# Attention row sums from ones beside the values, re-laid through memory; key projection one quarter earlier in a turn

**Profile.** How to read it: one execution, slowest core, us unless ns; L and a number is a source line. 1 busy time by engine, 2 the same in 40 slices (tenths; PEclk the granted TensorE clock), 3 DMA queues, 4 the chain that set the end, 5 groups by cost and what they waited for, 6 DMA issues and landing times. The chain is left out here.

```text
span 2890.1 us, 72535 instructions
## 1 busy us (share of the span) xinstructions
PE 2407.0 (83%) x27250; PEld 1745.9 (60%) x27250; DVE 1629.4 (56%) x4320; ACT 1379.1 (48%) x2075; POOL 978.4 (34%) x1061
## 2 busy tenths in 40 slices
PE   4788786789996899989999995999868888259993
PEld 2455454479984555557777773666535555159892
DVE  3789998534443677732222224888857888413333
ACT  2555553323332566645445453666646666124441
POOL 4446775634442211100000000122111355734445
PEclk8998887889997999989999997999979999579996
DMA  3101111156663221100000001111111112157667
GB/s 108 24 23 38 39 42 34 56 187 206 211 197 104 76 55 51 44 9 0 0 0 0 0 0 44 42 42 42 38 34 28 40 54 53 51 162 218 216 225 228
DMA packets 142850, 218.34 MB, mean 76 GB/s; under 512 B 27049, under 2 KB 93873, under 8 KB 142066
## 3 DMA queue, kind: packets, MB, share of 16 engines
q1 hardware_dynamic: 96386, 89.98, 12.0%
q10 hardware_dynamic: 28944, 89.19, 9.4%
q0 software_dynamic: 17280, 35.95, 3.6%
HBM read 156.03 MB, written 43.35 MB: 69 GB/s over the span
## 5 line engine op out<-in xcount | busy, mean ns | idle before, releaser
L1676 DVE TENSOR_REDUCE mx<-psS 128x16 f32<-128x1024 f32 x264 | 322.3, 1221 | 162.6 <-PE psS L1202 161.4
L684 POOL DMA_INDIRECT yg<-ysb,yidx x284 | 275.6, 970 | 355.4 <-DVE ysb L2130 163.7
L796 ACT ACTIVATE work<-psT 128x1024 f32<-128x1024 f32 x260 | 266.0, 1023 | 253.9 <-PE psT L1211 252.2
L1202 PE MATMUL psS<-kexp,qT 64*64 64x512 f32 x2112 | 295.2, 628 | 61.2 <-DMA kexp<-kT 49.5
L790 ACT ACTIVATE work<-work 128x1024 f32<-128x1024 f32 x264 | 278.2, 1054 | 141.6 <-DVE work L1678 134.6
L483 POOL TENSOR_TENSOR ve<-mv,eps 128x4 f32<-128x4 f32 x85 | 17.1, 201 | 927.5 <-DVE mv L1652 927.1
L1678 DVE TENSOR_TENSOR work<-psS,mx 128x1024 f32<-128x1024 f32 x264 | 323.2, 1224 | 9.0
L1211 PEld LDWEIGHTS psT<-ident,work 128*128 128x128 f32 x2080 | 245.3, 148 | 126.3 <-issue 69.3
L1211 PE MATMUL psT<-ident,work 128*128 128x128 f32 x2080 | 294.8, 287 | 2.2 <-ACT work L796 1.6
L1535 PEld LDWEIGHTS psY<-w_ffn,work 128*128 128x128 f32 x1988 | 244.6, 192 | 11.1 <-issue 2.1
L1535 PE MATMUL psY<-w_ffn,work 128*128 128x128 f32 x1988 | 245.6, 275 | 2.8 <-DVE ysb L2133 1.6
(11 more groups left out here) (265 smaller groups left out, 4659.5 us busy)
## 6 DMA issues: line engine op xcount, KB each, us to landing
w_ffn<-in_wmoe ACTq DMA_DIRECT2D x71, 578.0 KB, 3.9
w_ffn<-in_wmoe ACTq DMA_DIRECT2D x71, 576.0 KB, 3.8
ctxT<-in_ctxT SPq DMA_DIRECT2D x76, 256.0 KB, 2.7
xin<-xg SPq DMA_DIRECT2D x142, 132.0 KB
kexp<-kT SPq DMA_DIRECT2D x1152, 16.0 KB
gio<-yg SPq DMA_DIRECT2D x16, 512.0 KB, 4.0
work<-yg SPq DMA_DIRECT2D x16, 512.0 KB, 6.4
m_int<-in_mask_bk SPq DMA_DIRECT2D x36, 128.0 KB, 3.1
```

Of the source, the lines that this page charges most:

```text
L684: e.indirect_dma_start(out=yg, out_offset=bass.IndirectOffsetOnAxis(ap=yidx[:, b, t:t + 1], axis=0), in_=ysb[:, b, t, :], in_offset=None, ...
L796: e.activation(pT[:, s % 2, :], psT[:, :], ACT.Copy).then_inc(pt_ok, 1)
L1202: m = e.matmul(psS[64 * half:64 * half + 64, 512 * k:512 * k + 512], qT[64 * k:64 * k + 64, b, c:c + SEQ], kexp[64 * k:64 * k + 64, b, :, ...
L1676: e.tensor_reduce(mx[:, :], src, AX, ALU.max).then_inc(s_max, 1)
```

**Old kernel.**

| | before |
|---|---|
| time, median of 3 (range) | 2889.3 us (2884.36 to 2890.73) |
| profiled execution: time; span | 2891.95 us; 2890.1 us |
| TensorE busy over the span | 2407.0 us (83%) |
| VectorE busy | 1629.4 us (56%) |
| ScalarE busy | 1379.1 us (48%) |
| GpSimd busy | 978.4 us (34%) |
| granted TensorE clock, mean | 0.918 |
| TensorE busy, 1000 to 1200 us (layer 1's attention) | 47.1 to 48.0 us in each 50 |
| VectorE busy, 250 to 450 us (layer 0's attention) | 44.5 to 47.3 us in each 50 |

**Task.**

```python
H, DH = 16, 8                                  # heads, head width
h = layernorm(x)                               # [8192, 128]
q, k, v = h @ Wq, ctx @ Wk, ctx @ Wv           # layer 0: rotary on k and v
s = (q_h @ k_h.T) / sqrt(DH)                   # per sequence and head, 64 x 64
p = exp(s - max(s)); p = p / sum(p)            # masked in layers 1 and 2
x = x + tanh(g) * (concat_h(p @ v_h) @ Wo + bo)
...
# behind the attentions: layer 0 mixture of experts, layer 1 dense experts,
# layer 2 a quantised linear layer, layer 3 mixture of experts
```

**Patch.** A value block of 32 columns now holds the values of two heads (16 columns, as before block-diagonal over the two sequences of a tile) and 16 columns of ones in the same pattern, so one product gives both the weighted values and the row sums. `psO` then holds two tiles instead of four: ScalarE copies it to SBUF after quarters 1 and 3 (`heads_out`) and stores the chunk to device memory; SyncE loads it back in the order of heads, row sums first, then values (`heads_in`). The reciprocals and the multiplication of a chunk move to quarter 2 of the next turn. The separate products with ones, the reduction of layer 0 and its turned reciprocals go. The value projection of layers 1 to 3 uses `psY`; the key projection moves from quarter 2 to quarter 1.

```diff
+    rawd = nc.dram_tensor("rawd", (2, 2, P, CW), F32, kind="Internal").ap()
 ...
-        ones2 = sb("ones2", [P, 2, 32])
+        raw = sb("raw", [P, 2, CW])
+        vsum = sb("vsum", [P, 2, CW])
 ...
 # SyncE
+                def heads_in(i, u):
+                    b = u % 2
+                    e_ = 16 * (lay * (CHUNKS // 2) + u // 2 + 1)
+                    sp.wait_ge(raw_st[b], e_ if i is None else i * 16 + e_)
+                    src = rawd[b].rearrange("h (c v j) n -> (h c) v j n", c=4, v=2)
+                    for v in (1, 0):
+                        sp.dma_start(vsum[:, v, :], src[:, v, :, :]).then_inc(raw_ld, 16)
 ...
                 def turn(i, u):
+                    if i is not None or u > 0:
+                        heads_in(i, u - 1)
                     ctx_load(i, u + 3)
 ...
 # GpSimd, layer 0
-                    behind_weighing(u, 2)
                     if lay == 0:
                         rope_k(None, u + 2)
+                    behind_weighing(u, 2)
 ...
 # ScalarE
+            def heads_out(lay, i, u, h):
+                e.wait_ge(pv_ps, val(i, u, LT, K0 + lay * TILES + 2 * h + 2))
 ...
+                e.activation(raw[:, :, 2 * P * h:2 * P * h + 2 * P], psO[:, :].rearrange("p (a n) -> p a n", a=2), ACT.Copy)\
+                    .then_inc(raw_ok, 1)
+                if h == 1:
+                    e.wait_ge(raw_ok, val(i, u, 2, lay * 2 * CHUNKS + 2))
+                    e.wait_ge(at_sb, val(i, u, 1, K0 + lay * CHUNKS))
+                    e.dma_start(rawd[u % 2].rearrange("h p n -> p h n"), raw[:, :, :]).then_inc(raw_st[u % 2], 16)
 ...
             def inverse(lay, i, u):
-                if lay in SUMS:
 ...
-                e.wait_ge(pv_ps, val(i, u, LT, K0 + lay * TILES + LT))
+                e.wait_ge(raw_ld, val(i, u, 32, 32 * (lay * CHUNKS + 1)))
                 e.wait_ge(at_sb, val(i, u, 1, K0 + lay * CHUNKS))
-                e.activation(rden[:, :], psY[:, :], ACT.Ln).then_inc(ln_d, 1)
+                e.activation(rden[:, :], vsum[:, 1, :], ACT.Ln).then_inc(ln_d, 1)
 ...
-            def reciprocals(lay, i, u):
 ...
 # ScalarE, a turn
+                        if s == 2 and (i is not None or u > 0):
+                            inverse(lay, i, u - 1)
                         p_high(lay, i, *ahead(u, s, 1))
                         exps(lay, i, *ahead(u, s, 2))
                         if s == 0:
                             v_out(lay, i, u + 1)
-                        if s == 2:
+                        if s == 1:
                             k_out(lay, i, u + 2)
-                    inverse(lay, i, u)
+                        if s % 2 == 1:
+                            heads_out(lay, i, u, s // 2)
 ...
 # TensorE
             def v_proj(lay, i, u):
 ...
-                            m = e.matmul((psY if j else psQ)[64 * par:64 * par + 64, t * SEQ:(t + 1) * SEQ], ctxT[:, u % 2, t * SEQ:(t + 1) * SEQ],
+                            m = e.matmul((psY if j or lay else psQ)[64 * par:64 * par + 64, t * SEQ:(t + 1) * SEQ], ctxT[:, u % 2, t * SEQ:(t + 1) * SEQ],
 ...
             def weigh(lay, i, u, s):
                 if s == 0:
                     v_ready(e, lay, i, u)
-                    e.wait_ge(at_sb, val(i, u, 1, lay * CHUNKS + K0))
+                if s % 2 == 0 and (i is not None or lay + u + s > 0):
+                    e.wait_ge(raw_ok, val(i, u, 2, lay * 2 * CHUNKS + s // 2))
                 e.wait_ge(pt_ok, val(i, u, LT, lay * NT + s + 1 + K0))
                 for half in range(2):
                     for hi in range(2):
                         for c in range(4):
                             at = (c + 4 * hi) * P + 64 * half
-                            m = e.matmul(psO[32 * c:32 * c + 32, s * P + 64 * half:s * P + 64 * half + 64],
-                                         v2[:, b, 2 * s + half, 64 * c + 16 * hi:64 * c + 16 * hi + 32],
-                                         pT[:, s % 2, at:at + 64], start=(hi == 0), stop=(hi == 1))
-                for hi in range(0 if lay in SUMS else 2):
-                    for c in range(4):
-                        at = (c + 4 * hi) * P
-                        m = e.matmul(psY[32 * c:32 * c + 32, s * P:(s + 1) * P], ones2[:, hi, :], pT[:, s % 2, at:at + P],
-                                     start=(hi == 0), stop=(hi == 1))
+                            to = hi * 2 * P + s % 2 * P + 64 * half
+                            m = e.matmul(psO[32 * c:32 * c + 32, to:to + 64],
+                                         v2[:, b, 2 * s + half, 64 * c + 32 * hi:64 * c + 32 * hi + 32],
+                                         pT[:, s % 2, at:at + 64], start=True, stop=True)
                 m.then_inc(pv_ps, 1)
-            def turn_rec(lay, i, u):
 ...
-                        if s == 2:
+                        if s == 1:
                             k_proj(lay, i, u + 2)
 ...
 # VectorE
-            def sums(lay, i, u, s):
 ...
             def normalise(lay, i, u):
                 e.wait_ge(y_ps, val(i, u, 1, K0 + lay * CHUNKS))
-                if lay in SUMS:
-                    e.wait_ge(pv_ps, val(i, u, LT, K0 + lay * TILES + LT))
+                e.wait_ge(raw_ld, val(i, u, 32, 32 * (lay * CHUNKS + 1)))
                 e.wait_ge(rd_ok, val(i, u, 1, lay * CHUNKS + 1))
-                e.tensor_tensor(aT[:, :], psO[:, :], rden[:, :], ALU.mult).then_inc(at_sb, 1)
+                e.tensor_tensor(aT[:, :], vsum[:, 0, :], rden[:, :], ALU.mult).then_inc(at_sb, 1)
 ...
-                    normalise(lay, i, u)
+                        if s == 2 and (i is not None or u > 0):
+                            normalise(lay, i, u - 1)
```

More of the change, by code:

```diff
@@ L40 @@
 N_CONST = 19
-N_INIT = 17
+N_INIT = 16
 RSTEPS = {1: 13}
@@ L269, in qbase @@
             return NP * sum(QUSES[:lay]) + (lay + 1 if lay else 0)
-        def sum_base(lay):
-            return CHUNKS * sum(n in SUMS for n in range(lay))
         def ahead(u, s, by):
@@ L389, in attention @@
                     y_load(None, 2)
[L390 to L395, removed]
+                turn(None, 0)
+                turn(None, 1)
+                with sp.Fori(0, (CHUNKS - 6) // 2) as i:
+                    turn(i, 2)
+                    turn(i, 3)
+                for u in range(CHUNKS - 4, CHUNKS):
+                    turn(None, u)
+                heads_in(None, CHUNKS - 1)
                 sp.wait_ge(kexp_in, 16 * H * NK * (lay + 1))
@@ L468, in _ @@
                 fill(v2[:, b, :, :], 0.0)
[L470 to L475, removed]
+            e.wait_ge(init, 11)
+            for b in range(2):
+                for par in range(2):
+                    fill(v2[64 * par:64 * par + 64, b, :, :].rearrange("p t (x y) -> p (t x) y", y=32)
+                         [:, :, 16 + DH * par:16 + DH * par + DH], 1.0)
+            e.wait_ge(init, 15)
             e.drain().then_inc(init, 1)
@@ L796, in p_high @@
                 e.activation(pT[:, s % 2, :], psT[:, :], ACT.Copy).then_inc(pt_ok, 1)
[L798 to L804 removed]
+            def heads_out(lay, i, u, h):
+                e.wait_ge(pv_ps, val(i, u, LT, K0 + lay * TILES + 2 * h + 2))
+                if h == 0 and (i is not None or u > 0 or lay > 0):
+                    n = 16 * (lay * (CHUNKS // 2) + (u + 1) // 2)
+                    e.wait_ge(raw_st[(u + 1) % 2], n if i is None else i * 16 + n)
+                e.activation(raw[:, :, 2 * P * h:2 * P * h + 2 * P], psO[:, :].rearrange("p (a n) -> p a n", a=2), ACT.Copy)\
[4 more added lines that the diff above has]
+                    e.dma_start(rawd[u % 2].rearrange("h p n -> p h n"), raw[:, :, :]).then_inc(raw_st[u % 2], 16)
@@ L898, in turn @@
                             xt(ATT[lay], i, u + 2)
+                        if s == 2 and 0 < u <= CHUNKS:
+                            inverse(lay, i, u - 1)
                         if inside:
@@ L903, in turn @@
                             v_out(lay, i, u + 1)
-                        if s == 2 and inside:
+                        if s == 1 and inside:
                             k_out(lay, i, u + 2)
@@ L907, in turn @@
                             to16(i, u)
-                    if inside:
-                        inverse(lay, i, u)
+                        if s % 2 == 1 and inside:
+                            heads_out(lay, i, u, s // 2)
                     if quantised:
@@ L982, in attention_routed @@
                             xt(ATT[lay], None, u + 2)
-                        if s == 3 and inside and lay in SUMS:
-                            reciprocals(lay, None, u)
+                        if s == 2 and 0 < u <= CHUNKS:
+                            inverse(lay, None, u - 1)
                         if inside:
@@ L989, in attention_routed @@
                             v_out(lay, None, u + 1)
+                        if s == 1 and inside and lay == 0:
+                            v_place(u + 1)
+                        if s == 1 and inside:
+                            k_out(lay, None, u + 2)
```

(27 more changed lines are left out.)

38 lines of the change are left out of this document (9 added, 29 removed).

**Estimate beforehand.** The prediction took TensorE as nearly full in layer 1, with the loop of scores, maximum and difference pacing quarter 2. It summed 60 + 45 - 10 = 95 us gained, giving 2794 us, between 2735 and 2860.

**Outcome.** Change in run time: -1.9%.

| | before | after |
|---|---|---|
| time, median | 2889.3 us | 2833.4 us (8 runs, 2827.3 to 2839.8) |
| after / before | | 0.981, 95% interval 0.9796 to 0.9823 |
| profiled execution: time; span | 2891.95; 2890.1 us | 2826.5; 2824.6 us |
| TensorE busy over the span | 2407.0 us | 2309.2 us |
| VectorE busy | 1629.4 us | 1586.3 us |

The kernel is 56 us faster by the medians; the two profiled executions are 65.5 us apart. In these the four attentions gain 26, 11, 18 and 19 us between their first and last weighing product (74.6 us together), and what lies between and around them gives 9 us back.

What follows compares the result with a forecast made beforehand.

Steps and rivals of the forecast that it cites:

- TensorE bounds the attentions, so that its freed time comes through: Layers 1 to 3: TensorE is nearly full, and dropping the products with ones gains some 20 us each, together 60 us.
- the loop of scores, maximum and difference: Quarter 2, with the key projection gone too: short of TensorE work, so this loop of about 4 us sets the pace.
- A turn of 17.4 us: Layer 1: a turn falls from 18.66 us by 1.3 us, as not all of TensorE's freed 2.2 us comes through.
- Layer 0 gains 45 us from reductions and earlier keys: Layer 0: 77.3 us of VectorE reductions go and 44.6 us of key waits mostly go; overlapping, they count 45 us.
- The early keys: Layer 0: keys start a quarter earlier, so TensorE's 44.6 us of waits for spread keys should mostly go.
- The trip is hidden and costs 10 us: Sums' store and loads: back 9 to 10 us into the next turn, before ScalarE needs them; 10 us for misses.
- The rival that was named: Sums come 4 us late, blocking ScalarE's queue in all 64 turns: 256 us lost, about 3040 us; slower had chance 0.08.

**Why the prediction was right in its direction and wrong in its reasons.**

**The measured gain is that of a new order of work more than that of the work taken away.** The forecast was a gain of 95 us, to 2794 us; the change made the kernel 56 us faster, 2833.4 against 2889.3 us. Taken apart in one order of steps: the key projection moved early alone costs 23 us (2887 to 2910 us); leaving out the row sums beside that, with 64 in their place, brings 39 us (2870 us); projecting the values into `psY`, a buffer that the queries do not need, brings 33 us (2838 us); copying `psO` out and moving reciprocals and multiplication from the turn's end into quarter 2 of the next turn brings 54 us (2784 us); and the way through memory gives 49 us back (2833 us). The last two re-orderings bring 87 us, and 64 us are left of them when the cost of the early keys is taken off.

The sizes hold for this order of steps. The sums were worth 39 us beside the early keys, 11 us in the old order, and TensorE's part of them, the products, 37 us in the new one (2870 us with products of the same size put back into the changed kernel). That kernel, with the trip and with as much work for TensorE as before in layers 1 to 3, still beat the kernel before by 19 us. With the trip's 49 us added, the new order is worth some 68 us by this way of counting; that is an estimate, worked out from these two measured differences, and the reductions of layer 0 are gone in it too.

**The main cause in the trace.** Before, VectorE waited in 48 of 64 turns for ScalarE's reciprocals, with the next maximum and difference behind that multiplication in its queue, and the scores that come next wait for that difference, which frees `psS`. A turn's first quarter in layer 1 of the kernel before, from one start of the scores' mask products to the next:

```profile
1110.20 0.41 PE L1197 MATMUL psS<-negm,ident 64*64 64x512 bf16 x4
...
1111.53 0.69 DVE L1692 TENSOR_TENSOR aT<-psO,rden 128x512 f32<-128x512 f32 x1 [2.27 <-ACT rden L808]
...
1112.14 1.22 DVE L1676 TENSOR_REDUCE mx<-psS 128x16 f32<-128x1024 f32 x1
...
1114.76 0.41 PE L1197 MATMUL psS<-negm,ident 64*64 64x512 bf16 x4 [0.16 <-DVE work L1678]
```

The view of the multiplication's line gives VectorE's idle time ahead of it (us, times): in the kernel before

```profile
L1692 DVE TENSOR_TENSOR aT<-psO,rden x64: 674/692/693, 81.4 to 2464.3; 128x512 f32<-128x512 f32 x64
...
  ACT rden L808: 85.2, 48
```

in the kernel before with early keys and without sums

```profile
L1692 DVE TENSOR_TENSOR aT<-psO,rden x64: 683/692/693, 83.5 to 2452.7; 128x512 f32<-128x512 f32 x64
...
  ACT rden L808: 112.6, 60
```

in the changed kernel without its trip

```profile
L1664 DVE TENSOR_TENSOR aT<-raw,rden x64: 675/679/693, 99.0 to 2366.2; 128x512 f32<-128x512 f32 x64
...
  ACT rden L806: 3.2, 3
```

and in the changed kernel, where 8 waits are left, the one at layer 1's end 9.73 us long

```profile
L1682 DVE TENSOR_TENSOR aT<-vsum,rden x64: 676/682/3066, 101.8 to 2414.9; 128x512 f32<-128x512 f32 x64
...
  ACT rden L824: 37.8, 8
```

In the kernel before, this wait was nearly covered: between 1000 and 1200 us the scores waited only 1.3 us for VectorE's difference, since TensorE was busy anyway. With the row sums left out of the old order the kernel still took 2877 us. In layer 1 (means over some 13 turns, from one start of the scores' mask products to the next) quarters 1 and 3 got 0.4 us shorter each and quarter 0 got 0.5 us longer (4.53 to 5.05 us), as the maximum now started 2.47 instead of 1.94 us after the mask products, and the scores' waits for the difference rose from 1.3 to 8.2 us. TensorE's products and VectorE's wait each covered the other, so taking one away alone brought little. The last step before the trip, with the multiplication moved out of the turn's end, gives quarter 0 back: it fell from 5.08 to 4.02 us, and the maximum started after 1.35 instead of 2.46 us. The prediction had named neither this wait nor that of the queries for the values' copy, whose removal shortened quarter 1 from 5.65 to 4.77 us.

**TensorE bounds the attentions, so that its freed time comes through (60 us in layers 1 to 3).** The sum came near: 11, 18 and 19 us, together 48, but by luck: re-orderings that the forecast did not name gained more, and the trip took part of it back. The step that failed is the reason. TensorE was busy for 94% of layer 1, and yet its freed time alone brought 3, 4 and -2 us in the three layers. With products of the same size put back into the changed kernel it took 2870 us: of the 105 us that they hold in the queue, 37 count. The prediction was right that quarter 2 falls to the loop of scores, maximum and difference, of about 4 us: it lasts 4.01 us, where it was 4.30 us. The Trainium skill says in "Perfetto Trace Analysis", under "Identifying the Most-Contended Engine", that the busy share of matrix products is not a good measure of how close a kernel is to the roofline, because pipelined instructions look smaller in the trace. This case bears the caution out in so far as a share of 94% did not tell what work taken off TensorE is worth, with 11 us gained from the removal alone. A turn of 17.4 us was forecast for layer 1; the turns measure 18.0 us in the mean, and 17.13 us without the trip.

**Layer 0 gains 45 us from reductions and earlier keys.** It gained 26. The waits for keys did go (44.6 to 10.9 us), but neither part counts for much alone: without the reductions layer 0 took 407.2 us (406.6 before), with early keys alone 401.6 us, with both 384.9 us. Each covered the other. The 5 us of the early keys are no more than layer 0 differed by between two kernels with the same code in it (380.2 and 385.2 us), and the granted clock over it varied too, from 0.88 to 0.92.

**The early keys.** They were booked as a gain in layer 0. Moved alone they cost 23 us: in layer 1 they make quarter 1 last 6.09 instead of 5.04 us, while quarter 2 only falls from 4.30 to 4.02 us. In the changed kernel they are needed all the same: put back into quarter 2 there, the time was 3023 us: SyncE issues one spread of keys for 10.9 us, the loads of the sums go out behind it, and ScalarE waited 349.7 us for them, in all 64 chunks.

**The trip is hidden and costs 10 us.** This term was mis-sized. The sums were expected 9 to 10 us into the next turn, from landing times of 4.0 us for 512 KB in the kernel before, and ScalarE at 10 to 11 us. In a turn of layer 1 (from 1103.05 us) ScalarE was ready after 10.4 us, as forecast, but the sums were there only after 11.9 us: the two loads took 7.2 us and the whole trip 10.45 us from the store's issue. ScalarE waited 38.3 us in 33 chunks inside the layers. Each layer's end shows a trip that nothing hides, 31.4 us of waits in four chunks, which was not in the sum at all. Without store and loads the kernel took 2784 us: the trip costs 49 us, about half inside the layers and half behind their last weighing products. The Trainium skill says in "Trainium Kernel Development and Optimization", under "Key Constraints", that transfers issued from SyncE, ScalarE and GpSimd share the same 16 DMA engines and interleave; the trace agrees, as the 256 KB context loads, whose code is unchanged, land after 4.8 instead of 2.7 us, and after 2.7 us again when the trip alone is left out.

**The rival that was named**, sums that come late and hold up ScalarE's queue, was set at 4 us in all 64 turns, 256 us, for a time of 3040 us. In the changed kernel it happened in part: 33 waits inside the layers, 1.2 us each in the mean. With the keys back in quarter 2 it came in full, 349.7 us of waits in 64 chunks and 3023 us; so it is the early keys that keep it away. Taking the reciprocals out of that queue's way, behind the exponentials, is no cure: it made the kernel 72 us slower (2906 us), and VectorE then waited 113 us for them, against 37.8 us.

What stays open: copying `psO` out was not separated from moving the multiplication by a kernel of its own; in layer 1 the earlier maximum accounts for all of their gain, in the other layers this was not worked out. The new order with neither trip nor any work taken away was not tried. And the granted clock was lower in the slowest of these kernels (0.885 with the keys back, 0.902 with the reciprocals later, 0.914 in the changed kernel); how much of their time is the clock's was not measured.

**What to carry to other kernels.**

An engine that is busy for 94% of a stage need not be the only bound: before work is taken from it, look for what stands in the queues of the others between one turn of the loop and the next, even where the wait is covered now. The length of each part of the loop, kernel by kernel, shows which limit takes over. An operation that waits for another engine's late result belongs where the loop does not pass behind it, and a later stage of the pipeline can be worth more than the work saved. A trip through memory that fits into the turn on paper should be counted with the landing times of the traffic it joins, and once in full at the end of every stage.

**What the runs showed of the hardware.**

A 512 KB store followed by two dependent loads of 256 KB took 8.25 us from the store's issue to the first use where the core had little else to do (behind layer 1's last weighing, 1209.83 to 1218.08 us), and 10.45 us inside a turn. The 16 transfers of 16 KB that spread the keys occupy SyncE's queue for 10.9 us, 0.68 us each with the gaps between them; in the changed kernel that is more than half of a turn of layer 1.
